# The first norm of a graph-network kernel: statistics instruction, tile by tile, x in four transfers

## Chip, cores and metric

The kernel runs on one core of one Trainium2 chip. The metric is the device time of one execution in microseconds (us), the median over several executions. TensorE is called PE, VectorE DVE, ScalarE ACT, GpSimd POOL and SyncE SP. Each engine works through its own list of instructions in order. They wait for one another by semaphores: `then_inc` on the instruction that produces, `wait_ge` ahead of the one that consumes.

## What is computed

x has 2048 rows of 256 features, adj is 2048 x 2048, and everything is float32.

```
h = maximum((x - mean(x)) / sqrt(var(x) + 1e-5), 0)          # the first norm, per row
S = adj + I;  Rf = S / rowsum(S);  Rb = S / colsum(S)[:, None]
Xf = Xb = Xa = h;  Z = 0
for s in 0, 1:
    logits = (Xa @ W1) @ W2 @ (Xa @ W3).T                     # 2048 x 2048
    A = softmax(logits over the smallest set of columns that holds 0.9 of the mass)
    Xf, Xb, Xa = Rf @ Xf, Rb @ Xb, A @ Xa
    Z += Xf @ U1[s] + Xb @ U2[s] + Xa @ U3[s]
out = x + layernorm(h + Z) * gamma + beta
```

## The kernel before

The 2048 rows are 16 tiles (`NT`) of 128 rows; a tile has its rows on the 128 partitions. Every engine's list is written out by hand, and its order is the order of the program text. The start of the kernel, on which the change works, has four stages.

**Loads.** SP issues x in two transfers of eight tiles each (1 MB), then W1, W2 and W3 (the last in two transfers), then the first two row tiles of adj.

**First norm**, on two groups of eight tiles (`LN_ROWS`). For each group `center` on DVE sums the rows, divides by 256 and subtracts the mean in place; ACT squares the centered group (`norm_squares`); `variance` on DVE sums the squares; POOL raises variance + eps to the power -0.5 (`inverse_root`); `scale` on DVE multiplies; and ACT writes `relu` of it to `hy`, which is h. In between PE makes W1 @ W2: two transposes of W1 (line 589), an ACT copy, four small matmuls (line 593), and two ACT copies (line 914) into `w12`. PE starts on these only when all of the weights have landed.

**Projections**, tile by tile. PE transposes tile t+1 of h (`transposes`, line 604), ACT copies the transposed tile to SBUF (`copy_xt`, line 925), PE multiplies it by the weights into one of two PSUM banks (`project`, line 613, eight matmuls), and DVE reads the bank in four instructions (`read_projection`, lines 1234 to 1238) as high and low parts of queries and keys. `project(t)` waits until DVE has read bank t-2. The list of PE is: transposes(0), then transposes(t+1), project(t) for each t.

**Behind the projections.** ACT copies h to its high part (line 1027, two instructions of eight tiles), then sums the keys (`sum_keys`, line 970). DVE subtracts to get the low part (`split_h`, line 1224, two instructions) and then takes the row maxima of the first logits (`row_maximum`, line 1278). PE makes the first logits (lines 710 and 711), the 32 matmuls of `key_means` (line 700), which wait for `sum_keys`, and then, tile of adj by tile, transposes of S (line 742) and the products of S with the high and low parts of h (`sh_products`, lines 751 and 752). PE waited for both low parts once, behind `key_means`.

From there on two steps of 16 tiles follow: logits, softmax, the search for the threshold of the 0.9 mass, masking, and the products. In step 1 `mask` cuts elements equal to the threshold with two `match_replace` instructions (line 1405) in every tile; a tile with more than 16 of them in some row goes through `mend`, which cuts 8 more at a time.

Of the kernel before, what the change touches and what calls it, by code (L numbers as in the profile page):

```python
# [26 lines left out]
F32 = mybir.dt.float32  # L27
# [8 lines left out]
P = 128  # L36
# [17 lines left out]
LN_ROWS = ((0, 8), (8, 16))  # L54
# [53 lines left out]
def gnn_kernel(nc, x, adj, w1, w2, w3, u1, u2, u3, gamma, beta, out):  # L108
    ctx = ExitStack()
    with ctx:  # L110
# [5 lines left out]
        def sb(name, shape, dt=F32):  # L116
            size = {F32: 4, F32R: 4, F8: 1, I32: 4}[dt]
            for d in shape[1:]:
                size *= d
            where = arena["at"]  # L120
            arena["at"] += -(-size // 32) * 32
            return at(name, shape, dt, where), where
# [32 lines left out]
        e, o = sb("e", [P, NK, N])  # L155
        squares = [at(f"squares{i}", [P, NT // 2, D], F32, o + 8192 * (i + 1)) for i in range(2)]
# [13 lines left out]
        cand, _ = sb("cand", [P, NSEG, 8])  # L170
        top, _ = sb("top", [P, NC])
# [36 lines left out]
        power, _ = sb("power", [P, NT // 2])  # L208
# [12 lines left out]
        x_loaded = [sem("x_loaded0"), sem("x_loaded1")]  # L221
# [6 lines left out]
        centered, squared, var_set, rstd_set = sem("centered"), sem("squared"), sem("var_set"), sem("rstd_set")  # L228
        normed, h_set = sem("normed"), sem("h_set")
# [84 lines left out]
        def _(sp):  # L314
            for c in range(2):
                sp.dma_start(x_in[:, 8 * c:8 * c + 8, :],
                             x[c * N // 2:(c + 1) * N // 2, :].rearrange("(t p) d -> p t d", p=P)).then_inc(x_loaded[c], 16)
            sp.dma_start(w1_in[:, :, :], w1.rearrange("(k p) a -> p k a", p=P)).then_inc(w_loaded, 16)
            sp.dma_start(w2_in[:, :], w2).then_inc(w_loaded, 16)
            for c in range(2):  # L320
                sp.dma_start(w33[:, :, c * DA:(c + 1) * DA], w3.rearrange("(k p) a -> p k a", p=P)).then_inc(w_loaded, 16)

# [52 lines left out]
        def _(pool):  # L375
# [17 lines left out]
            def inverse_root(n):  # L393
                pool.wait_ge(var_set, n + 1)
                first, last = LN_ROWS[n]
                r = rstd[:, first:last]
                pool.tensor_tensor(r, r, power[:, 0:last - first], ALU.pow).then_inc(rstd_set, 1)

            inverse_root(0)
            inverse_root(1)  # L400

# [182 lines left out]
        def _(pe):  # L584
# [14 lines left out]
            def transposes(t):  # L599
                b = t % 2  # L600
                pe.wait_ge(h_set, t // 8 + 1)
                wait(pe, xt_copied, t - 1)
                for j in range(2):
                    last = nc.tensor.transpose(trp[b][:, j * P:(j + 1) * P], hy[:, t, j * P:(j + 1) * P], ident[:, :])
                last.then_inc(staged_t, 1)
# [139 lines left out]
            def sh_products(u, half):  # L745
                if half == 0:
                    wait(pe, acc_read, u)
                pe.wait_ge(lo_done, 4 * u + 2 * half + 2)
                for b in range(NT // 2):
                    j = half * NT // 2 + b  # L750
                    nc.tensor.matmul(acc[:, :], st_hi[:, half, b, :], h_split[:, j, :], start=(j == 0), stop=False)  # L751
                    last = nc.tensor.matmul(acc[:, 0:D], st_lo[:, half, b, :], h_split[:, j, 0:D], start=False, stop=(j == NT - 1))  # L752
                last.then_inc(st_used, 1)
# [64 lines left out]
            pe.wait_ge(h_lo_set, 2)  # L818
# [81 lines left out]
        def _(act):  # L900
            relus = [0]

            def norm_squares(n, src, dst):
                first, last = LN_ROWS[n]
                act.wait_ge(centered, n + 1)
                nc.scalar.activation(dst[:, 0:last - first, :], src[:, first:last, :], ACT.Square).then_inc(squared, 1)

            norm_squares(0, x_in, squares[0])
            act.wait_ge(w1t_made, 1)
            nc.scalar.copy(w1_t[:, :, :], ms[0:DA, 0:2 * P]).then_inc(w1t_copied, 1)  # L910
            norm_squares(1, x_in, squares[1])
# [4 lines left out]
            for c in range(2):  # L916
                rows = slice(8 * c, 8 * c + 8)
                act.wait_ge(normed, c + 1)
                nc.scalar.activation(hy[:, rows, :], x_in[:, rows, :], ACT.Relu).then_inc(h_set, 1)
# [101 lines left out]
            copy_xt(0)  # L1021
            for t in range(NT):
                if t + 1 < NT:
                    copy_xt(t + 1)
            for c in range(2):
                rows = slice(8 * c, 8 * c + 8)
                nc.scalar.copy(h_split[:, rows, 0:D], hy[:, rows, :]).then_inc(h_hi_copied, 1)
# [145 lines left out]
        def _(dve):  # L1173
# [6 lines left out]
            def center(n, src):  # L1180
                first, last = LN_ROWS[n]
                view, m = src[:, first:last, :], mean[:, first:last]
                seq.step(V.tensor_reduce(m, view, AX_X, ALU.add))
                seq.step(V.tensor_scalar(m, m, 1.0 / D, None, ALU.mult))
                V.tensor_tensor(view, view, m.unsqueeze(2).to_broadcast([P, last - first, D]),
                                ALU.subtract).then_inc(centered, 1)

            def variance(n, squared_rows):
                first, last = LN_ROWS[n]
                r = rstd[:, first:last]  # L1190
                dve.wait_ge(squared, n + 1)
                seq.step(V.tensor_reduce(r, squared_rows[:, 0:last - first, :], AX_X, ALU.add))
                V.tensor_scalar(r, r, 1.0 / D, LN_EPS, ALU.mult, ALU.add).then_inc(var_set, 1)

            def scale(n, src):
                first, last = LN_ROWS[n]
                view, r = src[:, first:last, :], rstd[:, first:last]
                dve.wait_ge(rstd_set, n + 1)
                return V.tensor_tensor(view, view, r.unsqueeze(2).to_broadcast([P, last - first, D]), ALU.mult)

# [11 lines left out]
            for n in range(2):  # L1212
                dve.wait_ge(x_loaded[n], 16)
                center(n, x_in)
            for n in range(2):
                variance(n, squares[n])
            for n in range(2):
                scale(n, x_in).then_inc(normed, 1)

            def split_h():  # L1220
                for c in range(2):
                    rows = slice(8 * c, 8 * c + 8)
                    dve.wait_ge(h_hi_copied, c + 1)
                    V.tensor_tensor(h_split[:, rows, D:2 * D], hy[:, rows, :], h_split[:, rows, 0:D].bitcast(F32),
                                    ALU.subtract).then_inc(h_lo_set, 1)
# [268 lines left out]
            split_h()  # L1494
            for n in range(NT):
                row_maximum(0, n)
                if live(n - 1):
                    read_acc(0, n - 1)
                if live(n - 2):
                    read_flags(0, n - 2)  # L1500
                for j in range(4):
                    split_lo(n, j)
                if live(n - 2):
                    mask(0, n - 2)
                if live(n - 1):
                    search(0, n - 1)
# [91 lines left out]
```

## Time and profile before

| | |
|---|---|
| median of 3 runs | 960.98 us (960.57 to 961.88) |
| the profiled execution | 962.84 us, of which the span of the profile is 961.0 us |
| PE busy | 825.3 us, 86% of the span |
| DVE busy | 747.4 us, 78% |
| ACT busy | 557.6 us, 58% |
| POOL busy | 550.4 us, 57% |
| mean granted clock of PE | 0.954 of full speed |

The span goes from the first to the last instruction that the profiler recorded. Busy shares are means over stages with different limits, so what an edit is worth has to be read in its own stage; here that is the first 65 us. Matmuls of PE are pipelined, so the duration shown for one is longer than the distance to the next.

### The profile page before, as it was taken

To read this page: it belongs to the slowest core of one execution; us is meant where nothing else is said; L and a number is where in the kernel's file an instruction comes from. 1 tells how busy PE (TensorE), PEld (TensorE's weight loads), DVE (VectorE), ACT (ScalarE), POOL (GpSimd) and SP (SyncE) were. 2 spreads that over 40 slices of the span, in tenths; PEclk is the share of its full clock that TensorE was granted. 3 is DMA by queue.
4 is the path that set the end of the run, shared out by engine and by line. 5 is a ranking of instruction groups with operands and counts; after the bars stand their busy time and mean duration, and the time that the engine had idled before them with its cause. 6 is when DMAs were issued, how large, how long until landed. Compare 5 with 4: busy or idle time off the path is not lost. (4 is left out here: it accounts for less than half of the span.)

```text
span 961.0 us, 14180 instructions
## 1 busy us (share of the span) xinstructions
PE 825.3 (86%) x4326; PEld 692.6 (72%) x4326; DVE 747.4 (78%) x1950; ACT 557.6 (58%) x761; POOL 550.4 (57%) x1407
## 2 busy tenths in 40 slices
PE   0886999999999999989968598997979888969996
PEld 0775888878888777869867477776757776757775
DVE  6668899989999898624366688889798888878963
ACT  2365565666656665336866466775747767754222
POOL 3015454556544564135787658886877888775221
PEclk9978999999999999989989799998989999988999
DMA  5039666767677764000000052122222220730311
GB/s 184 1 113 269 206 201 204 217 194 239 199 194 226 195 197 132 1 1 1 1 1 1 1 193 107 51 89 89 88 88 88 89 88 2 245 117 1 120 79 65
DMA packets 25300, 109.99 MB, mean 114 GB/s; under 512 B 2944, under 2 KB 10880, under 8 KB 19072
## 3 DMA queue, kind: packets, MB, share of 16 engines
q1 hardware_dynamic: 22912, 92.23, 26.1%
q0 software_dynamic: 2304, 16.78, 9.2%
q8 instruction: 35, 0.57, 0.2%
q14 instruction: 49, 0.40, 0.1%
HBM read 73.35 MB, written 35.65 MB: 113 GB/s over the span
## 5 line engine op out<-in xcount | busy, mean ns | idle before, releaser
L1015 ACT COPY pt<-trp 128x512 f32<-128x512 f32 x128 | 72.1, 587 | 141.9 <-PE trp L786 137.2
L995 ACT ACTIVATE junk<-e,tr 128x2048 fp8e4<-128x2048 f32 x64 | 128.1, 2001 | 24.8 <-POOL tr L311 22.0
L800 PE MATMUL ms<-xa,pt 128*128 128x256 f32 x512 | 126.0, 396 | 10.9 <-ACT pt L1015 10.6
L1003 ACT ACTIVATE junk<-e,tr 128x2048 fp8e4<-128x2048 f32 x64 | 128.4, 2006 | 3.5
L800 PEld LDWEIGHTS ms<-xa,pt 128*128 128x128 f32 x512 | 98.0, 199 | 27.4 <-issue 15.0
L800 PE MATMUL ms<-hy,pt 128*128 128x256 f32 x512 | 115.9, 379 | 0.8 <-ACT pt L1015 0.8
L1300 DVE MAX8 cand<-win 128x8 f32<-128x128 f32 x512 | 105.4, 279 | 2.2
L800 PEld LDWEIGHTS ms<-hy,pt 128*128 128x128 f32 x512 | 94.8, 190 | 13.4 <-issue 1.2
L786 PE MATMUL trp<-ident,e 128*128 128x128 f32 x512 | 73.9, 285 | 35.0 <-DVE p_inv L1428 33.6
L1289 DVE SCALAR_TENSOR_TENSOR win<-e,tr 128x1024 f32<-128x1024 f32 x64 | 83.0, 1297 | 23.2 <-POOL tr L311 21.9
L786 PEld LDWEIGHTS trp<-ident,e 128*128 128x128 f32 x512 | 63.3, 147 | 47.6 <-DVE p_inv L1428 38.2
L751 PE MATMUL acc<-h_split,st_hi 128*128 128x512 f32 x256 | 96.9, 416 | 0.0
L1405 DVE MATCH_REPLACE8 e<-ties,e 128x2048 f32<-128x2048 f32 x36 | 81.9, 2276 | 0.0
L1426 DVE SCALAR_TENSOR_TENSOR e<-e,t_star 128x2048 f32<-128x2048 f32 x32 | 75.3, 2355 | 7.8 <-issue 5.7
L1278 DVE TENSOR_REDUCE neg_max<-lg 128x1 f32<-128x2048 f32 x32 | 73.0, 2280 | 9.8 <-PE lg L711 9.8
L477 POOL TENSOR_SCALAR cut<-found 128x1 f32<-128x1 f32 x32 | 13.2, 414 | 117.2 <-DVE pick L1326 103.2
L752 PE MATMUL acc<-h_split,st_lo 128*128 128x256 f32 x256 | 73.1, 286 | 0.0
L989 ACT ACTIVATE e<-lg,neg_max 128x2048 f32<-128x2048 f32 x32 | 63.2, 1976 | 8.9 <-DVE neg_max L1278 8.6
L751 PEld LDWEIGHTS acc<-h_split,st_hi 128*128 128x128 f32 x256 | 50.0, 195 | 10.6
L710 PE MATMUL lg<-k_hi,q_both 128*128 128x512 f32 x128 | 54.5, 426 | 3.0 <-DVE k_lo L1246 1.7
L1283 DVE TENSOR_TENSOR st_lo<-trp,st_hi 128x512 fp32r<-128x512 f32 x64 | 43.3, 686 | 17.7 <-ACT st_hi L982 16.8
L982 ACT CAST st_hi<-trp 128x512 fp32r<-128x512 f32 x64 | 37.4, 586 | 33.0 <-PE trp L742 31.9
(229 smaller groups left out, 2108.0 us busy)
## 6 DMA issues: line engine op xcount, KB each, us to landing
s_rows<-in_adj_dram SPq DMA_DIRECT2D x16, 1024.0 KB, 9.0
st_store<-st_hi SPq DMA_DIRECT2D x32, 512.0 KB, 3.2
st_store<-st_lo SPq DMA_DIRECT2D x32, 512.0 KB, 4.1
colacc<-in_adj_dram POOLq DMA_DIRECT2D x16, 1024.0 KB, 11.0
st_even<-st_store SPq DMA_DIRECT2D x8, 2048.0 KB, 7.7
st_odd<-st_store SPq DMA_DIRECT2D x8, 2048.0 KB, 8.1
x_in<-in_x_dram SPq DMA_DIRECT2D x2, 1024.0 KB, 7.1
x_again<-in_x_dram SPq DMA_DIRECT2D x1, 2048.0 KB, 11.3
```

The costliest lines, as they stand in the source:

```text
L751: nc.tensor.matmul(acc[:, :], st_hi[:, half, b, :], h_split[:, j, :], start=(j == 0), stop=False)
L752: last = nc.tensor.matmul(acc[:, 0:D], st_lo[:, half, b, :], h_split[:, j, 0:D], start=False, stop=(j == NT - 1))
L786: last = nc.tensor.transpose(trp[j % 2][:, b * P:(b + 1) * P], e[:, a % NK, cols], ident[:, :])
L800: last = nc.tensor.matmul(ms[:, 0:D], pt[:, j % 2, b, :], rhs[:, i, :], start=(i == 0), stop=(i == NT - 1))
L995: nc.scalar.activation(junk[:, :], e[:, k, :], ACT.Relu, bias=tr[:, k, 0:1], scale=-1.0, accum_out=gs[:, k, 0:1], saturate=False).then_inc ...
L1003: nc.scalar.activation(junk[:, :], e[:, k, :], ACT.Sign, bias=tr[:, k, 0:1], scale=-1.0, accum_out=gs[:, k, 1:2], saturate=False).then_inc ...
L1015: nc.scalar.copy(pt[:, j % 2, :, :], trp[j % 2][:, :]).then_inc(pt_copied, 1)
L1278: V.tensor_reduce(neg_max[:, k:k + 1], lg[:, :], AX_X, ALU.max, negate=True).then_inc(max_done, 1)
L1289: yield h, V.scalar_tensor_tensor(win[:, :], part, threshold, part, op, ALU.mult, accum_out=sc[:, sums + h:sums + h + 1])
L1300: last = V.max(cand[:, h * NSEG // 2 + i, :], win[:, i * P:(i + 1) * P])
L1405: yield V.match_replace(row, ties[:, 8 * i:8 * i + 8], row, 0.0)
L1426: seq.step(V.scalar_tensor_tensor(e[:, k, :], e[:, k, :], t_star[:, k:k + 1], e[:, k, :], ALU.is_ge, ALU.mult, accum_out=p_sum[:, k:k + 1]))
```

## The change

x comes in four transfers of four tiles, with W1 and W2 issued behind the first, W3 behind the second. DVE takes mean and variance of each tile with one statistics instruction (`bn_stats`) and one that combines its six numbers per row (`bn_aggr`). POOL makes, for a group of four tiles, -mean, variance + eps, its power -0.5, and -mean times that, in four instructions instead of one. ACT makes h from x tile by tile, `relu(x * rstd - mean * rstd)`, in one instruction (`first_norm`): tiles 0 and 1 among the copies of the weights, tile t+2 behind the copy of the transposed tile t. The high parts of h are made by ACT in groups of four tiles behind the copies of tiles 5, 8, 11 and 15, the low parts by DVE behind the readings of tiles 7, 10 and 13 and behind the first row maximum. `hy`, `h_split` and all that follows are otherwise as before.

```diff
-LN_ROWS = ((0, 8), (8, 16))
+LN_ROWS = ((0, 4), (4, 8), (8, 12), (12, 16))
...
         def _(sp):
-            for c in range(2):
-                sp.dma_start(x_in[:, 8 * c:8 * c + 8, :],
-                             x[c * N // 2:(c + 1) * N // 2, :].rearrange("(t p) d -> p t d", p=P)).then_inc(x_loaded[c], 16)
+            def load_x(c):
+                first, last = LN_ROWS[c]
+                sp.dma_start(x_in[:, first:last, :],
+                             x[first * P:last * P, :].rearrange("(t p) d -> p t d", p=P)).then_inc(x_loaded[c], 16)
+
+            load_x(0)
             sp.dma_start(w1_in[:, :, :], w1.rearrange("(k p) a -> p k a", p=P)).then_inc(w_loaded, 16)
             sp.dma_start(w2_in[:, :], w2).then_inc(w_loaded, 16)
+            load_x(1)
             for c in range(2):
                 sp.dma_start(w33[:, :, c * DA:(c + 1) * DA], w3.rearrange("(k p) a -> p k a", p=P)).then_inc(w_loaded, 16)
+            load_x(2)
+            load_x(3)
...
             def inverse_root(n):
-                pool.wait_ge(var_set, n + 1)
                 first, last = LN_ROWS[n]
-                r = rstd[:, first:last]
-                pool.tensor_tensor(r, r, power[:, 0:last - first], ALU.pow).then_inc(rstd_set, 1)
-
-            inverse_root(0)
-            inverse_root(1)
+                r, m = rstd[:, first:last], mean[:, first:last]
+                pool.wait_ge(var_set, last)
+                var = moments[:, first:last, 1:2].rearrange("p t a -> p (t a)")
+                seq.settle()
+                seq.mark(pool.tensor_scalar(m, moments[:, first:last, 0:1].rearrange("p t a -> p (t a)"), -1.0, None, ALU.mult))
+                seq.step(pool.tensor_scalar(r, var, 1.0, LN_EPS, ALU.mult, ALU.add))
+                seq.step(pool.tensor_tensor(r, r, power[:, 0:last - first], ALU.pow))
+                pool.tensor_tensor(m, m, r, ALU.mult).then_inc(rstd_set, 1)
+
+            for n in range(len(LN_ROWS)):
+                inverse_root(n)
...
             def transposes(t):
                 b = t % 2
-                pe.wait_ge(h_set, t // 8 + 1)
+                pe.wait_ge(h_set, t + 1)
...
             def sh_products(u, half):
                 if half == 0:
+                    pe.wait_ge(h_lo_set, 4)
                     wait(pe, acc_read, u)
...
-            pe.wait_ge(h_lo_set, 2)
...
-            norm_squares(0, x_in, squares[0])
+            def first_norm(t):
+                n = [last for _, last in LN_ROWS].index(-(-(t + 1) // 4) * 4)
+                act.wait_ge(rstd_set, n + 1)
+                nc.scalar.activation(hy[:, t, :], x_in[:, t, :], ACT.Relu, bias=mean[:, t:t + 1],
+                                     scale=rstd[:, t:t + 1]).then_inc(h_set, 1)
+
+            def split_h(first, last):
+                rows = slice(first, last)
+                act.wait_ge(h_set, last)
+                nc.scalar.copy(h_split[:, rows, 0:D], hy[:, rows, :]).then_inc(h_hi_copied, 1)
+
             act.wait_ge(w1t_made, 1)
             nc.scalar.copy(w1_t[:, :, :], ms[0:DA, 0:2 * P]).then_inc(w1t_copied, 1)
-            norm_squares(1, x_in, squares[1])
+            first_norm(0)
             act.wait_ge(w12_made, 1)
...
-            for c in range(2):
-                rows = slice(8 * c, 8 * c + 8)
-                act.wait_ge(normed, c + 1)
-                nc.scalar.activation(hy[:, rows, :], x_in[:, rows, :], ACT.Relu).then_inc(h_set, 1)
+            first_norm(1)
...
-            copy_xt(0)
             for t in range(NT):
-                if t + 1 < NT:
-                    copy_xt(t + 1)
-            for c in range(2):
-                rows = slice(8 * c, 8 * c + 8)
-                nc.scalar.copy(h_split[:, rows, 0:D], hy[:, rows, :]).then_inc(h_hi_copied, 1)
+                copy_xt(t)
+                if t + 2 < NT:
+                    first_norm(t + 2)
+                if t in (5, 8, 11):
+                    split_h(4 * (t // 3) - 4, 4 * (t // 3))
+            split_h(12, 16)
             sum_keys(0)
...
-            for n in range(2):
+            for n, (first, last) in enumerate(LN_ROWS):
                 dve.wait_ge(x_loaded[n], 16)
-                center(n, x_in)
-            for n in range(2):
-                variance(n, squares[n])
-            for n in range(2):
-                scale(n, x_in).then_inc(normed, 1)
-
-            def split_h():
-                for c in range(2):
-                    rows = slice(8 * c, 8 * c + 8)
-                    dve.wait_ge(h_hi_copied, c + 1)
-                    V.tensor_tensor(h_split[:, rows, D:2 * D], hy[:, rows, :], h_split[:, rows, 0:D].bitcast(F32),
-                                    ALU.subtract).then_inc(h_lo_set, 1)
+                for t in range(first, last):
+                    V.bn_stats(stats[:, t, :], x_in[:, t, :]).then_inc(stats_set, 1)
+                for t in range(first, last):
+                    dve.wait_ge(stats_set, t + 1)
+                    V.bn_aggr(moments[:, t, :], stats[:, t, :]).then_inc(var_set, 1)
+
+            def split_h(first, last):
+                rows = slice(first, last)
+                dve.wait_ge(h_hi_copied, last // 4)
+                V.tensor_tensor(h_split[:, rows, D:2 * D], hy[:, rows, :], h_split[:, rows, 0:D].bitcast(F32),
+                                ALU.subtract).then_inc(h_lo_set, 1)
...
             for t in range(NT):
                 read_projection(t)
-            split_h()
+                if t in (7, 10, 13):
+                    split_h(4 * (t // 3) - 8, 4 * (t // 3) - 4)
+            row_maximum(0, 0)
+            split_h(12, 16)
             for n in range(NT):
-                row_maximum(0, n)
+                if n:
+                    row_maximum(0, n)
```

## Rows read from the trace of the kernel before

**Rows 1.** Stretches: length, then busy us (instructions) by engine, granted clock, DMA.
```profile
15.00:30.00 15.00, 1.60 (x6) 1.23 (x7) 10.63 (x7) 6.58 (x7) 5.69 (x3) 1.00 0.00 0
...
30.00:50.00 20.00, 19.94 (x148) 18.30 (x146) 14.97 (x56) 5.74 (x15) 0.00 (x0) 1.00 0.00 1
```
**Rows 2.** Timeline of the start: start us, duration us, engine, line, operation.
```profile
0.73 1.28 ACT L906 ACT_TABLE_LOAD   x1 [0.73 <-PEq L1588]
...
0.73 1.07 SPq L316 DMA_DIRECT2D x_in<-in_x_dram  x2
...
4.43 1.41 SPq L321 DMA_DIRECT2D w<-in_L_gnn_W_dram  x2
...
10.90 0.61 PE L589 MATMUL ms<-ident,w_in 128*64 128x128 f32 x2 [10.90 <-DMA w<-in_L_gnn_W_dram]
...
13.69 1.11 PE L593 MATMUL acc<-w_in,w_t 64*128 64x64 f32 x4 [2.19 <-ACT w_t L910]
...
18.02 0.41 ACT L914 COPY w<-acc 128x128 f32<-128x128 f32 x2
...
18.73 1.66 POOL L397 TENSOR_TENSOR rstd<-rstd,power 128x8 f32<-128x8 f32 x1 [13.34 <-DVE rstd L1193]
...
21.05 3.61 POOL L397 TENSOR_TENSOR rstd<-rstd,power 128x8 f32<-128x8 f32 x1 [0.66 <-DVE rstd L1193]
...
25.25 1.08 PE L604 MATMUL trp<-ident,hy 128*128 128x128 f32 x4 [10.45 <-ACT hy L919]
...
29.49 2.08 PE L613 MATMUL acc<-xt_pair,w 128*128 128x128 f32 x8 [3.15 <-ACT xt_pair L925]
```
**Rows 3.** The transfers of x: from issue to landing.
```profile
DMA to landing us min/median/max: 5.9/7.1/8.4
```
**Rows 4.** The page, costliest groups: busy us, mean ns of one, idle before.
```profile
L1300 DVE MAX8 cand<-win 128x8 f32<-128x128 f32 x512 | 105.4, 279 | 2.2
```
**Rows 5.** Later instructions by line: ns min/median/max, first to last start.
```profile
L526 POOL TENSOR_TENSOR rstd<-sq_sum,power x5: 558/1078/2027, 719.3 to 955.4; 128x4 f32<-128x4 f32 x3, 128x3 f32<-128x3 f32 x1, 128x1 f32<-128x1 f32 x1
...
L1086 ACT ACTIVATE hy<-hy,sq_sum,rstd x16: 587/589/602, 741.4 to 956.3; 128x256 f32<-128x256 f32 x16
```
**Rows 6.** Timeline of the projections: PE, ACT and DVE, steady part and end.
```profile
42.55 0.29 DVE L1234 CAST q_both<-acc 128x128 fp32r<-128x128 f32 x1
...
42.66 1.13 PE L613 MATMUL ms<-xt_pair,w 128*128 128x128 f32 x8
42.70 0.37 ACT L925 COPY xt_pair<-trp 128x256 f32<-128x256 f32 x1 [0.80 <-PE trp L604]
...
43.90 0.29 DVE L1234 CAST q_both<-ms 128x128 fp32r<-128x128 f32 x1 [0.21 <-PE ms L613]
...
45.08 0.29 DVE L1234 CAST q_both<-acc 128x128 fp32r<-128x128 f32 x1
...
49.36 3.71 ACT L1027 CAST h_split<-hy 128x2048 fp32r<-128x2048 f32 x2
...
52.32 0.29 DVE L1238 TENSOR_TENSOR k_lo<-ms,k_hi 128x128 fp32r<-128x128 f32 x1
```
**Rows 7.** Timeline behind the projections.
```profile
52.65 4.49 DVE L1224 TENSOR_TENSOR h_split<-hy,h_split 128x2048 fp32r<-128x2048 f32 x2
...
52.96 1.91 ACT L970 ACTIVATE junk<-k_hi 128x2048 fp8e4<-128x2048 f32 x1
...
55.02 4.77 PE L700 MATMUL ms<-k_sum,q_both 128*128 128x1 f32 x32 [0.27 <-ACT junk L970]
...
63.83 0.78 PE L751 MATMUL acc<-h_split,st_hi 128*128 128x512 f32 x1
```
**Rows 8.** A stretch with a lower granted clock (columns as in rows 1).
```profile
59.00:61.00 2.00, 2.00 (x11) 2.00 (x12) 0.34 (x1) 0.40 (x2) 0.80 (x3) 0.50 0.00 0
```
**Rows 9.** Timeline of a mended tile in step 1, DVE.
```profile
643.07 0.29 DVE L1401 TENSOR_SCALAR ties<-count_up,cut,t_star 128x8 f32<-128x8 f32 x1 [1.45 <-issue]
...
646.20 0.29 DVE L1401 TENSOR_SCALAR ties<-count_up,cut,t_star 128x16 f32<-128x16 f32 x1 [0.41 <-issue]
```

More of the change, by code:

```diff
@@ L154, in gnn_kernel @@
         q_both, _ = sb("q_both", [P, N], F32R)
-        e, o = sb("e", [P, NK, N])
-        squares = [at(f"squares{i}", [P, NT // 2, D], F32, o + 8192 * (i + 1)) for i in range(2)]
+        e, _ = sb("e", [P, NK, N])
         win, o = sb("win", [P, N // 2])
@@ L169, in gnn_kernel @@
         ident, _ = sb("ident", [P, P])
-        cand, _ = sb("cand", [P, NSEG, 8])
-        top, _ = sb("top", [P, NC])
+        cand, o = sb("cand", [P, NSEG, 8])
+        stats = at("stats", [P, NT, 6], F32, o)
+        top, o = sb("top", [P, NC])
+        moments = at("moments", [P, NT, 2], F32, o)
         csum, _ = sb("csum", [P, NC])
@@ L207, in gnn_kernel @@
         rstd, _ = sb("rstd", [P, NT])
-        power, _ = sb("power", [P, NT // 2])
+        power, _ = sb("power", [P, 4])
         ones, _ = sb("ones", [P, 1])
@@ L220, in gnn_kernel @@
         dve_seq, pool_seq = sem("dve_seq"), sem("pool_seq")
-        x_loaded = [sem("x_loaded0"), sem("x_loaded1")]
+        x_loaded = [sem(f"x_loaded{c}") for c in range(len(LN_ROWS))]
         w_loaded, u_loaded, gb_loaded = sem("w_loaded"), sem("u_loaded"), sem("gb_loaded")
@@ L227, in gnn_kernel @@
         consts_set = sem("consts_set")
-        centered, squared, var_set, rstd_set = sem("centered"), sem("squared"), sem("var_set"), sem("rstd_set")
-        normed, h_set = sem("normed"), sem("h_set")
+        stats_set, var_set, rstd_set, h_set = sem("stats_set"), sem("var_set"), sem("rstd_set"), sem("h_set")
         w1t_made, w1t_copied, w12_made, w12_copied = sem("w1t_made"), sem("w1t_copied"), sem("w12_made"), sem("w12_copied")
@@ L901, in _ @@
             relus = [0]
[L903 to L906, printed above, removed]
-            norm_squares(0, x_in, squares[0])
+            def first_norm(t):
[7 more added lines that the diff above has]
+                nc.scalar.copy(h_split[:, rows, 0:D], hy[:, rows, :]).then_inc(h_hi_copied, 1)
             act.wait_ge(w1t_made, 1)
             nc.scalar.copy(w1_t[:, :, :], ms[0:DA, 0:2 * P]).then_inc(w1t_copied, 1)
-            norm_squares(1, x_in, squares[1])
+            first_norm(0)
             act.wait_ge(w12_made, 1)
@@ L1178, in col @@
                 return sc[:, i:i + 1]
[L1180 to L1199, printed above, removed]
             def finish(n):
```

## The prediction, on record before the changed kernel ran

> **What bounds the kernel now.** I read the table of stretches first, since the change works in the first 65 us only. Between 15 and 30 us PE is busy for 1.60 of 15 us and moves no data of its own; from 30 to 50 us it is busy for 19.94 of 20 us [rows 1]. So the head is a wait of PE for h, and then the projections run at PE's rate. The timeline says what the wait is made of. The weights land at 10.90 us and W1 @ W2 could be made then; the first transposes of h start only at 25.25 us, released by ACT's h, and the first projection at 29.49 us, released by ACT's copy, which stood behind the second half of the norm [rows 2]. The norm is thus the chain that sets the time of the first projection: landing of x, sums, centering, squares, power, scaling, relu, each over eight tiles before the next engine may begin.
>
> In the steady part of the projections two tiles take 45.08 - 42.55 = 2.53 us, 1.26 us each. Of this DVE idles 0.21 us per two tiles, and a tile that it starts without idling takes 45.08 - 43.90 = 1.18 us. PE and DVE are nearly level there: any work given to DVE shows [rows 6]. Behind the last reading (52.32 + 0.29 = 52.61 us) the order is sum of the keys on ACT at 52.96, key means on PE from 55.02 for 4.77 us, then the transposes of S; the first product with h_split comes at 63.83 us. DVE's two low parts, 52.65 to 57.14 us, run beside all of this [rows 7]. They cost nothing today.
>
> **Part one, the head.** Before, project(0) starts at 29.49 us [rows 2]. After:
>
> *Landings.* The first transfer of x lands 5.9 us after 0.73, at 6.63 us, the second 8.4 us after about 1.25, at 9.65 us [rows 2, 3]; so 1 MB takes 3.0 us. Half of the first MB comes 1.5 us earlier, at 5.1 us (bounds 5.1 and 6.63). The weights landed 10.90 - 9.65 = 1.25 us behind 2 MB of x; they now stand behind 1 MB, so 6.63 + 1.25 = 7.9 us, and with the later issue of W3 (SP begins it at 4.43 us today) I take 8.2 us; bounds 7.9 and 10.90 (no gain). The last x lands where the weights do today, about 11 us. On SP's queue two more issues of about 0.5 us each (1.07 for two [rows 2]) stand ahead of the first tiles of adj, which are wanted only behind the key means: nothing.
>
> *Statistics.* No row shows this instruction. MAX8 over 128 elements comes every 105.4 / 512 = 0.21 us [rows 4]; another 128 elements cost 0.14 us at the rate of 4.49 us for 4096 [rows 7], so 0.35 us per tile. Upper bound: two passes, 0.6 us. Combining six numbers: 0.15 us (up to the 0.29 us of a 128-wide one [rows 6]). Four tiles: 4 x 0.5 = 2.0 us (up to 3.6), so 7.1 us.
>
> *POOL.* The power over four columns took 1.08 us in the median and 2.03 at most; over one column 0.56 [rows 5]. The three instructions around it do less than a one-column power: 0.3 us each (0.56 at most). Sum 2.0 us, up to 3.7: rstd for group 0 at 9.1 us (up to 12.4 with slow statistics). Today the power over eight columns took 1.66 us beside a reduction on DVE and 3.61 us beside a two-input multiply [rows 2]. The Trainium skill, GPSIMD Engine Reference, Key points, says that POOL shares its SBUF interfaces with DVE and contends with DVE instructions that have two SBUF inputs or run in a two-port mode. The two rows agree; by that rule the statistics, with one input, leave POOL at the median, and the sum stays as it is; with the upper durations it would be 1.7 us less.
>
> *Order on PE and ACT.* Transposes of W1 8.2 to 8.8 us (0.61), ACT copy to 9.25, four matmuls 1.11 us to 10.4 us; meanwhile ACT waits for rstd until 9.1 and does first_norm(0), whose nearest form takes 0.59 us [rows 5], to 9.85. The two copies into w12 (0.41) end at 10.9. PE transposes tile 0 to 11.5 and tile 1 to 12.1; ACT does first_norm(1) to 11.5 and copy_xt(0) to 12.0. project(0) starts at 12.2 us. Behind ACT's wait for rstd stands only the copy into w12, for which PE waits: if rstd came at 12.4 us, project(0) would start at about 14.9 us. The same if the weights land at 10.90. Gain: 29.49 - 12.2 = **17.3 us** (bounds 14.5 and 17.6). DVE ends the statistics of the last group at 11 + 2.0 = 13 us, before it can read projection 0 (12.2 + 2.1), so they hide; at 3.6 us they end at 14.6 and cost 0.3.
>
> **Part two, the projections.** ACT now does copy_xt (0.37) and first_norm (0.59) in each 1.26 us [rows 5, 6]; that fits. Three high parts of four tiles (half of 3.71 / 2 us, about 1.0 each [rows 6]) stand ahead of a copy_xt which then ends some 0.1 us before PE wants it: hidden, up to 0.3 us each if not. On DVE three low parts of four tiles lie inside the loop: 4.49 / 4 = 1.12, about 1.2 us with its wait [rows 7]. What was cover is now DVE's own critical list: 3 x 1.2 = 3.6 us, less the slack of 1.26 - 1.18 = 0.08 us in each of the last eight tiles, 0.6 us. **+3.0 us** (bounds 2.4 and 4.5). What waits behind them is the reading of tiles 8, 11 and 14, and project two tiles on, for its bank.
>
> **Part three, behind.** The high parts no longer delay sum_keys (52.61 to 52.96): -0.3 us [rows 7]. The fourth low part comes behind the first row maximum, 2.1 + 2.3 + 1.2 = 5.6 us after the last reading; its user comes 11.2 us after it [rows 7]. Nothing. The POOL power groups 1 to 3 end well ahead of tiles 4, 8 and 12. What follows has only waits on other engines, so an early start is carried to the end.
>
> **Sum.** 17.3 - 3.0 + 0.3 = 14.6 us. The profiled execution took 962.84 us (span 961.0 us and 1.84 around it): 948.2 us. The median of the runs shown is 960.98, lower by 1.86: **946.4 us**.
>
> **Rivals.**
> - *The weights set the head.* SP's small transfers land as late as today (10.90). For: their landing trails their issue by over 5 us [rows 2]. Against: half as much is ahead of them. 2.7 us less: 949.1 us. The slow statistics or POOL give about the same. Chance 0.12.
> - *The low parts are absorbed.* PE, not DVE, paces the loop after all. Against: DVE idles 0.21 us per two tiles. 943.4 us. Chance 0.07.
> - *PE's clock stays at its lower level through the loop,* since PE now stops for DVE. The first eight matmuls took 2.08 us, after an idle stretch, against 1.13 later [rows 2, 6], the ratio of 1.2 to 2.4 GHz (the record shows 1.00 there); and the record has 0.50 from 59 us, in the key means, which are narrow matmuls [rows 8]. 14 tiles at 0.95 us more, with the low parts then hidden: 17.6 - 13.3 = 4.3 us gained, 956.7 us. Against: PE stays busy for over 80% of the loop. Chance 0.06.
> - *A second table load on ACT.* The one load of today (1.28 us) stands ahead of the first Square [rows 2]; now the first function is a copy, and if the set chosen for it lacks the exponential, a second load falls into the first tile of step 0, where ACT's list is full: at least 1.28 us, 947.7 us. The Trainium skill, ScalarE: Activation LUTs, What ACT_TABLE_LOAD costs, gives about 2.66 us for a change of set, which would make it 949.1 us. Chance 0.05.
> - *Slower: more mended tiles.* The new variance rounds h otherwise, and the number of equal values at a threshold could grow in step 1. A mended tile costs its extra cut, 646.20 - 643.07 = 3.1 us [rows 9]. It decides the sign from (14.6 + 1.9) / 3.1, six more mended tiles, on: about 963 us and above. Equal values by the dozen do not come from rounding, and rounding would not make so many. Chance 0.02.
>
> **Numbers.** The forecast has 0.65, the rivals 0.32; 0.03 is left for a gain that gets lost downstream (no change 0.01) or another fault. 0.2% is 1.9 us, about what a measurement of this kernel can tell from no change. From 943 (low parts absorbed) to 951 us (late weights, and 4.5 instead of 3.0 us in the loop) the range holds the forecast, absorbed, late weights and the table load, some 0.85. Faster 0.96, same 0.02, slower 0.02.
>
> **What the profile after would show.** First transposes of h near 11 us and project(0) near 12.2; weights at 8.2; statistics every 0.35 us; POOL's power near 1.1 us; steady pitch 1.26 us up to tile 7; a gap on PE of about 1 us behind tiles 7, 10 and 13, with the last reading at 52.6 - 14.3 = 38.3 us; first product with h_split near 49 us; one table load; no more mended tiles than before. The prediction fails if the head starts past 15 us, if the loop is longer by over 5 us, or if the lead at 60 us is not the lead at the end.

## The result and the profile after

The changed kernel takes 946.13 us in the median (944.79 to 950.25, 4 runs) against 961.16 us (960.57 to 961.88, 4 runs): 15.0 us less, ratio 0.9851 with the 95% interval 0.9819 to 0.9882. Forecast were 946.4 us and a range of 943 to 951. The profiled execution took 945.67 us, its span is 943.9 us.

The timeline of the changed kernel's start, which answers to [rows 2] (start us, duration us):

```profile
0.73 0.44 SPq L317 DMA_DIRECT2D x_in<-in_x_dram  x1
...
2.99 1.02 SPq L325 DMA_DIRECT2D w<-in_L_gnn_W_dram  x2
...
4.82 1.41 DVE L1208 BATCH_NORM_STATS2 stats<-x_in 128x6 f32<-128x256 f32 x4 [4.82 <-DMA x_in<-in_x_dram]
...
8.24 0.60 PE L601 MATMUL ms<-ident,w_in 128*64 128x128 f32 x2 [8.24 <-DMA w<-in_L_gnn_W_dram]
8.40 0.20 POOL L409 TENSOR_TENSOR mean<-mean,rstd 128x4 f32<-128x4 f32 x1
...
9.15 0.60 ACT L918 ACTIVATE hy<-x_in,mean,rstd 128x256 f32<-128x256 f32 x1
...
10.44 0.43 ACT L931 COPY w<-acc 128x128 f32<-128x128 f32 x2 [0.70 <-PE acc L605]
...
10.93 1.19 PE L616 MATMUL trp<-ident,hy 128*128 128x128 f32 x4 [0.52 <-ACT w L931]
...
12.08 2.07 PE L625 MATMUL acc<-xt_pair,w 128*128 128x128 f32 x8
```

x lands at 4.82 us and rstd of the first group is complete at 8.60. But ACT comes to the first tile only behind its copy of W1, which had to wait for the weights (8.24 us). The first transposes of h are released by the copy into `w12` (line 931), not by h. So in the new head the weights are what comes last, and the norm is just ahead of them. The first projection starts at 12.08 us instead of 29.49.

The new instructions, grouped by form over the first 60 us (busy us, mean ns of one | idle before):

```profile
L918 ACT ACTIVATE hy<-x_in,mean,rstd 128x256 f32<-128x256 f32 x16 | 9.7, 604 | 0.0
L1208 DVE BATCH_NORM_STATS2 stats<-x_in 128x6 f32<-128x256 f32 x16 | 5.6, 414 | 6.4 <-DMA x_in<-in_x_dram 6.4
L1216 DVE TENSOR_TENSOR h_split<-hy,h_split 128x1024 fp32r<-128x1024 f32 x4 | 4.9, 1222 | 0.1
...
L408 POOL TENSOR_TENSOR rstd<-rstd,power 128x4 f32<-128x4 f32 x4 | 4.2, 1038 | 0.3
...
L1211 DVE BATCH_NORM_AGGREGATE moments<-stats 128x2 f32<-128x6 f32 x16 | 1.4, 154 | 0.0
```

The timeline of the loop and of what stands behind it, answering to [rows 6, 7]:

```profile
17.77 1.06 PE L625 MATMUL ms<-xt_pair,w 128*128 128x128 f32 x8
...
25.22 1.22 DVE L1216 TENSOR_TENSOR h_split<-hy,h_split 128x1024 fp32r<-128x1024 f32 x1
26.36 0.28 DVE L1226 CAST q_both<-acc 128x128 fp32r<-128x128 f32 x1
...
27.64 1.13 PE L625 MATMUL acc<-xt_pair,w 128*128 128x128 f32 x8 [0.96 <-DVE k_lo L1230]
...
38.05 0.29 DVE L1230 TENSOR_TENSOR k_lo<-ms,k_hi 128x128 fp32r<-128x128 f32 x1
38.37 1.91 ACT L984 ACTIVATE junk<-k_hi 128x2048 fp8e4<-128x2048 f32 x1 [3.19 <-DVE k_lo L1230]
38.39 0.50 PE L722 MATMUL lg<-k_hi,q_both 128*128 128x512 f32 x1 [2.26 <-DVE k_lo L1230]
...
40.43 3.73 PE L712 MATMUL ms<-k_sum,q_both 128*128 128x1 f32 x32
...
47.84 0.47 PE L764 MATMUL acc<-h_split,st_hi 128*128 128x512 f32 x1
```

The low part at 25.22 us costs PE an idle of 0.96 us two projections on. The last reading ends at 38.34 us, 14.3 us ahead of before (52.61). At the first exponential the lead is 16.1 us (64.70 against 48.62), in the third tile 17.1, and at the last exponential of step 1 still 16.7 us. So something behind the projections gave another 2 us, and nothing later took the lead back. The key means show a part of it: 3.73 us here, 4.77 us before, for the same 32 matmuls. The stretches around them (length, busy us by engine, granted clock, DMA), first of the kernel before, then of the changed one:

```profile
54.00:58.00 4.00, 3.73 (x29) 3.27 (x27) 4.00 (x3) 0.97 (x2) 0.00 (x0) 0.94 0.00 0
58.00:62.00 4.00, 3.60 (x17) 3.19 (x16) 1.94 (x2) 1.13 (x3) 1.24 (x3) 0.50 0.00 0
62.00:66.00 4.00, 3.76 (x15) 3.37 (x16) 2.17 (x4) 2.59 (x4) 0.00 (x0) 0.50 0.56 221
66.00:70.00 4.00, 4.00 (x18) 3.37 (x18) 0.00 (x0) 3.97 (x5) 2.27 (x5) 0.78 0.96 334
```
```profile
40.00:44.00 4.00, 4.00 (x35) 3.65 (x34) 3.39 (x2) 0.38 (x2) 0.00 (x0) 1.00 0.02 4
44.00:48.00 4.00, 3.36 (x19) 2.85 (x19) 1.42 (x3) 1.69 (x4) 1.25 (x3) 0.57 0.00 0
48.00:52.00 4.00, 4.00 (x22) 3.28 (x21) 1.29 (x2) 4.00 (x5) 0.99 (x3) 1.00 0.99 398
```

Before, the granted clock is at 0.50 (1.2 GHz) for some 10 us, here for some 3.5 us. The experiments had to tell whether that is the change's doing.

### The profile page after: what moved, and what is told of

Its sections match the earlier page's. It is cut to its first block and busy times, and to the rows that moved or that the text cites. A ratio compares the mean times of both kernels' runs of the same rounds, so it can differ in the third digit from the quotient of the medians.

```text
span 943.9 us, 14235 instructions
## 1 busy us (share of the span) xinstructions
PE 822.7 (87%) x4326; PEld 690.1 (73%) x4326; DVE 734.8 (78%) x1972; ACT 558.3 (59%) x775; POOL 552.2 (59%) x1421
## 5 line engine op out<-in xcount | busy, mean ns | idle before, releaser
L1009 ACT ACTIVATE junk<-e,tr 128x2048 fp8e4<-128x2048 f32 x64 | 128.1, 2001 | 24.7 <-POOL tr L311 21.8
L813 PEld LDWEIGHTS ms<-xa,pt 128*128 128x128 f32 x512 | 98.1, 200 | 26.5 <-issue 14.1
L1281 DVE SCALAR_TENSOR_TENSOR win<-e,tr 128x1024 f32<-128x1024 f32 x64 | 83.0, 1297 | 23.4 <-POOL tr L311 21.8
L764 PE MATMUL acc<-h_split,st_hi 128*128 128x512 f32 x256 | 94.9, 410 | 0.0
L1115 ACT ACTIVATE y_back<-acc,d_b 128x256 f32<-128x256 f32 x16 | 7.6, 474 | 82.8 <-issue 52.3
```

The costliest lines, as they stand in the source:

```text
L813: last = nc.tensor.matmul(ms[:, 0:D], pt[:, j % 2, b, :], rhs[:, i, :], start=(i == 0), stop=(i == NT - 1))
L1009: nc.scalar.activation(junk[:, :], e[:, k, :], ACT.Relu, bias=tr[:, k, 0:1], scale=-1.0, accum_out=gs[:, k, 0:1], saturate=False).then_inc ...
L1281: yield h, V.scalar_tensor_tensor(win[:, :], part, threshold, part, op, ALU.mult, accum_out=sc[:, sums + h:sums + h + 1])
```

## The experiments

The experiments come in three groups, 1 to 4, 5 to 7 and 8 to 10, each with its own runs of the kernel before (medians 962.76, 964.34 and 961.98 us). First projection (start), last reading (end) and the stretch of lower clock behind the loop (its half microseconds below 1.00) are from one profiled execution of each; "keys to exp" is the time from the start of the key sum to the start of the second exponential, the same work for PE in all but the ninth.

| kernel | median us | ratio to before (95%) | first projection | last reading | lower clock | keys to exp |
|---|---|---|---|---|---|---|
| before | 961.16 | 1 | 29.49 | 52.61 | 57 to 68 | 24.1 |
| changed | 946.13 | 0.9851 (0.9819 to 0.9882) | 12.08 | 38.34 | 44 to 48 | 21.8 |
| 1 changed, again | 948.2 | 0.9862 (0.9841 to 0.9883) | 12.18 | 38.35 | 43.5 to 50.5 | 22.7 |
| 2 low parts behind the loop | 942.45 | 0.9791 (0.9772 to 0.9810) | 12.13 | 35.25 | 40 to 50.5 | 24.1 |
| 3 low parts in the loop, alone | 965.95 | 1.0035 (1.0010 to 1.0059) | 29.40 | 55.09 | 56 to 70 | 25.9 |
| 4 weights last | 950.73 | 0.9885 (0.9865 to 0.9905) | 14.79 | 41.02 | 46.5 to 54 | 22.5 |
| 5 two groups of eight | 953.88 | 0.9897 (0.9871 to 0.9923) | 15.44 | 41.94 | 47.5 to 55 | 22.4 |
| 6 = 2, all weights first | 947.28 | 0.9817 (0.9795 to 0.9839) | 12.93 | 36.05 | 41 to 48.5 | 22.7 |
| 7 statistics twice | 955.39 | 0.9884 (0.9850 to 0.9918) | 12.68 | 39.81 | 41 to 55 | 25.9 |
| 8 = 2, W3 ahead of the second x | 941.58 | 0.9796 (0.9779 to 0.9814) | 10.88 | 34.37 | 40 to 47 | 22.5 |
| 9 = 8, wide matmuls in the key means | 943.66 | 0.9814 (0.9800 to 0.9828) | 10.84 | 33.59 | none | 24.7 |
| 10 changed, again | 949.07 | 0.9852 (0.9831 to 0.9872) | 11.98 | 37.47 | 38.5 to 56 | 27.1 |

The last column goes by the length of the lower stretch, whichever kernel it is: 21.8 us with some 3.5 us of it, 22.4 to 22.7 with some 7 (experiments 1, 4, 5, 6 and 8), 24.1 with some 10 (before and experiment 2), 25.9 with some 14 (3 and 7) and 27.1 with some 17 (10). The 2.3 us between before and changed in this column thus go with the lower clock, and with nothing else that PE does there.

**1. The changed kernel again.** No edit.

> The changed kernel once more, unchanged, to see how much its executions differ and by what. Its first profile led the kernel before by 14.3 us at the last reading of a projection and by 17.0 us later; the difference came while the granted clock was at 0.50 (about 57.8 to 67.6 us before, 44.1 to 47.3 us after). Theory A (the length of that lower stretch varies from one execution to the next and is no part of the change): median 944.5 to 947.5 us, single executions spread over 3 us or more, and in a new profile the lower stretch has another length while the last reading is again at 38.3 us. Theory B (the change shortens it for good): every profile has about 3 us of it, the lead is 17 us again, and times lie within 1.5 us.

Five executions took 944.9 to 950.74 us, median 948.2, 0.7 us above what theory A allowed; the last reading is at 38.35 us again, and the lower clock lasts some 7 us instead of 3.5, with 0.9 us more from keys to second exponential. The length of the stretch is thus not fixed by the kernel. The 17 runs of the kernel before in that group differ in the same way by their mean granted clock, which counts every such stretch of an execution: the four with 0.956 took 960.3 to 961.4 us, the two with 0.947 took 966.7 and 966.9.

**2. Low parts behind the loop.**

```diff
             for t in range(NT):
                 read_projection(t)
-                if t in (7, 10, 13):
-                    split_h(4 * (t // 3) - 8, 4 * (t // 3) - 4)
+            split_h(0, 4)
+            split_h(4, 8)
             row_maximum(0, 0)
+            split_h(8, 12)
             split_h(12, 16)
```

> The changed kernel, but with all four low parts behind the last reading: two ahead of the first row maximum, two behind it. Theory A (the three low parts in the loop lengthen it by what they take, and behind it they are covered by the logits and key means): last reading at 38.3 - 2.9 = 35.4 us, first product with h_split as long behind it as now, time 3 us less than the changed kernel, about 943 us. Rival B (PE is the pace of the loop after all, and the low parts are in its slack): last reading at 38 us, no change of time. Rival C (behind the loop they delay the row maximum and with it the first exponential): last reading 35.4 us but the first exponential no earlier than 48.6 us.

The last reading is 3.1 us earlier (35.25), the median 5.75 us below the changed kernel in the same group: 940 to 945.1 us against 944.9 to 950.7. Theory A holds for 3.1 of them. The executions with a mean granted clock of 0.954 are about as far apart, 942.23 and 942.45 us here, 944.9 and 946.17 us in experiment 1; the rest of the difference of the medians comes with other clocks. In this profile the logits follow the last reading with 1.30 us of idle PE ahead of them, as before, where the changed kernel has 2.26:

```profile
35.31 0.50 PE L722 MATMUL lg<-k_hi,q_both 128*128 128x512 f32 x1 [1.30 <-DVE k_lo L1230]
```

**3. High and low parts moved, alone,** in the kernel before (the edit to `split_h`, `row_maximum` and the wait in `sh_products` as in the change, with the high parts behind the copies of tiles 5, 8, 11 and 15).

> The kernel before, with only the high and low parts of h moved as in the change (high parts on ACT behind the copies of tiles 5, 8, 11, 15, low parts on DVE behind the readings of tiles 7, 10, 13 and behind the first row maximum); norm and loads as before. Theory A: loop 2.9 us longer, sum of keys 0.3 us closer behind it: 961.2 + 2.6 = 963.8 us, last reading at 52.6 + 2.9 = 55.5 us. Rival B (moving them is what shortened the stretch of lower clock): last reading 55.5 us but a time of 961 us or less.

+2.5 us at the last reading, +3.2 us in the median: this part of the change by itself makes the kernel slower, by a ratio of 1.0035. Its stretch of lower clock is the longer one. The last reading moved by less than the 2.9 us that were expected because of something ahead of the low parts: the second projection took 1.42 us in this profile and 1.91 us in that of the kernel before. The cost of the low parts shows without this in the time from the start of the fourth projection to the end of the last reading. The kernel before starts the fourth projection here:

```profile
35.10 1.13 PE L613 MATMUL ms<-xt_pair,w 128*128 128x128 f32 x8
```

and ends the last reading at 52.61, 17.51 us later. It is 17.51 us in all five profiles without low parts in the loop (before, 2, 6, 8, 9) and 20.56 to 20.58 us in all seven with them (in the timeline of the changed kernel from 17.77 to 38.34).

**4. Weights behind all of x.**

The edit in short; `(W1, W2)` and `(W3, two transfers)` stand for the lines that issue these weights:

```diff
             load_x(0)
-            (W1, W2)
             load_x(1)
-            (W3, two transfers)
             load_x(2)
             load_x(3)
+            (W1, W2)
+            (W3, two transfers)
```

> The changed kernel with the weights issued behind all four transfers of x. Theory A (the landing of the weights sets the head): weights at 10.9 us, first projection at 12.1 + 2.7 = 14.8 us, time 2.7 us above the changed kernel, about 948.8 us. Rival B (the statistics and POOL set it): rstd is ready at 8.6 us in both, so the first projection moves by less than 1 us and the time by as much.

First projection 14.79 us, 2.7 later, and the last reading 2.7 later; the median is 2.5 us above experiment 1. POOL had rstd ready at 8.53 us, while ACT was still waiting for the transposes of W1. Theory A holds: the landing of the weights sets the head.

**5. Two groups of eight with the new instructions.** `LN_ROWS = ((0, 8), (8, 16))`, x in two transfers, W1 and W2 behind the first, W3 behind the second, `power` eight wide.

> The changed kernel with its new instructions (statistics, four on POOL, relu tile by tile on ACT), but x again in two transfers of eight tiles and the statistics in two groups of eight; W1 and W2 still behind the first transfer, W3 behind the second. Theory A (the shorter chain per group gives the larger part of the head's gain, the four transfers and small groups the rest): first x at 6.6 us, eight statistics 3.4 us, POOL 2.6 us, rstd at 12.7 us, first projection at about 15 us, 2.9 us behind the changed kernel's 12.1; about 949 us. Rival B (the four transfers carry the gain): first projection past 20 us, over 954 us. Rival C (the weights set the head in any case): weights near 10.9 us, first projection 14.8 us, so the size of the groups gives nothing of its own; told from A by whether ACT waits for rstd or for the copy of W1 last.

```profile
10.52 1.67 POOL L406 TENSOR_TENSOR rstd<-rstd,power 128x8 f32<-128x8 f32 x1
...
11.59 0.61 PE L599 MATMUL ms<-ident,w_in 128*64 128x128 f32 x2 [11.59 <-DMA w<-in_L_gnn_W_dram]
...
12.24 0.36 ACT L925 COPY w_t<-ms 64x256 f32<-64x256 f32 x1 [10.23 <-PE ms L599]
12.27 0.21 POOL L407 TENSOR_TENSOR mean<-mean,rstd 128x8 f32<-128x8 f32 x1
...
12.51 0.60 ACT L916 ACTIVATE hy<-x_in,mean,rstd 128x256 f32<-128x256 f32 x1
```

ACT's copy of W1 ends at 12.60 us and rstd is complete at 12.48: the two are level, and A and C can't be told apart. What it settles: of the 17.4 us that the head gained, 14.1 come with the shorter chain of instructions and the tiles one by one on ACT (29.49 to 15.44), 3.4 with transfers and groups of half the size and the earlier weights that go with them. Experiment 4, with four groups but late weights, started at 14.79 us, so 2.7 of these 3.4 us are the landing of the weights. Rival B falls.

**6. All weights ahead of x,** with the low parts of experiment 2.

> The kernel of the second experiment (all low parts behind the loop), with all weights issued ahead of x. Theory A (with four groups the weights and rstd are nearly level): weights near 5.5 us, first x about 1 us later than now (5.8 us), rstd at 9.6 us, first projection at 11.4 us or so instead of 12.1; time 0.5 to 1 us less than the second experiment. Rival B (the landing of x sets it and loses as much as the weights gain): first projection at 12 us or later, no gain.

```profile
5.44 0.63 PE L601 MATMUL ms<-ident,w_in 128*64 128x128 f32 x2 [5.44 <-POOL ident L395]
...
6.99 1.41 DVE L1208 BATCH_NORM_STATS2 stats<-x_in 128x6 f32<-128x256 f32 x4 [6.99 <-DMA x_in<-in_x_dram]
...
10.57 0.20 POOL L409 TENSOR_TENSOR mean<-mean,rstd 128x4 f32<-128x4 f32 x1
...
10.81 0.60 ACT L918 ACTIVATE hy<-x_in,mean,rstd 128x256 f32<-128x256 f32 x1 [4.33 <-POOL mean L409]
11.31 0.41 ACT L931 COPY w<-acc 128x128 f32<-128x128 f32 x2
```

The 0.2 MB of weights ahead of it delay the first x by 2.2 us, not 1: SP issues x at 2.96 instead of 0.73 us. Rival B holds, and the stall stands in ACT's list: the copy into `w12` could be made from 7.6 us on and waits behind first_norm(0). The first projection starts 0.8 us later than in experiment 2. The two medians are of different groups; the intervals of the ratios (0.9817 and 0.9791) overlap.

**7. Statistics twice.** A second `bn_stats` of each tile into a spare buffer.

> The changed kernel with every statistics instruction issued twice, the first time into a spare buffer: 16 x 0.35 = 5.6 us more on DVE ahead of the readings. Theory A (the statistics hide beside landings and weights with about 1 us to spare, since DVE has no reading to do before 14.2 us): rstd of the first group 1.4 us later but still hidden behind the weights within 0.2 us, last statistics at 17.5 instead of 13.1 us, first reading at 17.5 us, last reading 2.5 to 3.3 us later, about 949 us. Rival B (their cost is on the path in full): last reading 5.6 us later. Rival C (the landing of the last x covers more): under 1 us.

```profile
16.53 0.37 DVE L1213 BATCH_NORM_AGGREGATE moments<-stats 128x2 f32<-128x6 f32 x4
16.81 0.26 DVE L1228 CAST q_both<-acc 128x128 fp32r<-128x128 f32 x1
```

5.2 us more of DVE moved the first reading from 14.19 to 16.81 us, but the last one by only 1.5 us, 0.6 of which the head has (the weights landed at 8.84 us). That is less than either A or B said: the first two projections take PE about 2.1 us each (2.07 and 1.91 for the eight matmuls), which leaves DVE the time to catch up. The statistics had 1.1 us to spare ahead of the first reading, and more behind it. The ratio of 0.9884 against 0.985 to 0.986 of the changed kernel is 2 to 3 us; the lower clock of this profile (41 to 55 us) has its part in that, and of its lead over the kernel before another 4.6 us are lost in step 1 (12.4 us at the last exponential of step 0, 7.8 at that of step 1).

**8. W3 ahead of the second x.** As experiment 2, with SP's list x, W1, W2, W3, x, x, x.

> The kernel of the second experiment (low parts behind the loop) with the two transfers of W3 ahead of the second x instead of behind it; the first x stays first. Theory A (the head is set by the last weight, 8.2 us, and rstd at 8.6 us has 1.8 us to spare ahead of the copies into w12): weights near 7 us, rstd unchanged, first projection near 11 us, 1 us earlier than 12.1; time 1 us less than the second experiment, 941.5 us. Rival B (as in the experiment with all weights first, the weights land no sooner than SP issues them and the small rows are slow): first projection at 12 us, no gain.

```profile
4.94 1.41 DVE L1208 BATCH_NORM_STATS2 stats<-x_in 128x6 f32<-128x256 f32 x4 [4.94 <-DMA x_in<-in_x_dram]
...
7.01 0.61 PE L601 MATMUL ms<-ident,w_in 128*64 128x128 f32 x2 [7.01 <-DMA w<-in_L_gnn_W_dram]
...
8.52 0.20 POOL L409 TENSOR_TENSOR mean<-mean,rstd 128x4 f32<-128x4 f32 x1
...
9.26 0.41 ACT L931 COPY w<-acc 128x128 f32<-128x128 f32 x2
...
10.88 2.07 PE L625 MATMUL acc<-xt_pair,w 128*128 128x128 f32 x8
```

First projection at 10.88 us, 1.2 earlier, and now rstd (8.72) and the weights are level. 941.58 us in the median (940.87 to 943.87): 20.4 us less than the kernel before and 7.5 us less than the changed kernel in the same group. This version beats both. That it also beats experiment 2 is shown by its profile alone, 1.2 us at the first projection and 0.9 at the last reading: the ratios to the kernel before, 0.9796 and 0.9791, don't tell the two apart.

**9. Wide matmuls among the key means.** As experiment 8, with one line in the loop of `key_means` in step 0; its result is not used.

```diff
                 for u in range(NT):
+                    if s == 0:
+                        nc.tensor.matmul(trp[1][:, :], q_both[:, u * P:(u + 1) * P], k_hi[:, 0:512], start=True, stop=True)
                     last = nc.tensor.matmul(ms[:, u:u + 1], ...)
```

> The kernel of the eighth experiment with, in step 0, one wide matmul (512 columns, its result is not used) ahead of each of the 16 groups of the key means. It costs 16 x 0.23 = 3.7 us of PE where the key means are on the path. Theory A (the narrow key means make the granted clock fall to 0.50 and are what differs from execution to execution): the clock stays at 1.00 from the first logits to the first product, sum of keys to second exponential takes about 21 + 3.7 us in every profile, the spread of times and the share of low clock shrink. Rival B (PE's idle stretches between the last projection, the logits and the transposes of S do it): the clock falls as before and the time is 3.7 us above the eighth experiment.

The stretches of this kernel, then those of experiment 10 (the changed kernel):

```profile
36.00:40.00 4.00, 4.00 (x28) 3.66 (x27) 4.00 (x3) 0.00 (x0) 0.00 (x0) 1.00 0.01 4
40.00:44.00 4.00, 4.00 (x29) 3.50 (x28) 0.45 (x1) 0.56 (x2) 0.49 (x2) 1.00 0.00 0
44.00:48.00 4.00, 2.94 (x20) 2.56 (x20) 2.58 (x4) 2.94 (x5) 0.76 (x2) 1.00 0.40 163
```
```profile
36.00:40.00 4.00, 2.47 (x8) 1.95 (x9) 1.37 (x5) 2.00 (x2) 0.00 (x0) 0.81 0.00 0
40.00:44.00 4.00, 4.00 (x20) 3.90 (x19) 3.36 (x2) 0.00 (x0) 0.00 (x0) 0.50 0.02 4
44.00:48.00 4.00, 4.00 (x20) 4.00 (x21) 0.07 (x1) 0.18 (x1) 0.44 (x2) 0.50 0.00 0
48.00:52.00 4.00, 3.36 (x16) 2.75 (x15) 2.04 (x3) 2.18 (x4) 0.81 (x2) 0.50 0.22 88
52.00:56.00 4.00, 4.00 (x15) 3.38 (x15) 0.72 (x2) 4.00 (x5) 1.22 (x4) 0.55 1.00 402
```

With wide matmuls between the narrow ones the granted clock stays at 1.00, 24.7 us pass from keys to the second exponential, just 21 + 3.7, and the five times lie within 2.0 us (943.51 to 945.51), against 3.0 us in experiment 8 and 4.3 in 10. PE's idle ahead of the logits is there as before (1.30 us). This is what theory A expects, and rival B does not. It shows, in one profile, that with wide matmuls there the clock stays up, and makes the narrow key means the likely cause of the lower clock where it falls during or behind them; as the filler also adds 3.7 us of work, it is not the proof of it. They are not the only cause: in experiments 3, 7 and 10 it fell before they began. It costs 2.1 us in the median all the same, as the filler is dearer than what it saves in the middling execution.

**10. The changed kernel once more,** beside 8 and 9.

> The changed kernel, unchanged, on the same chip as the eighth and ninth experiments, so that these have it beside them. Last reading at 38.3 us again; with the change's kernels of one chip compared, 14.3 us ahead of the kernel before at that point and 13 to 17 us in the medians, depending on the length of the stretches of lower clock; the eighth experiment is 4.1 us ahead of it.

Median 949.07 us, ratio 0.9852, as in the first measurement. The last reading is at 37.47, not 38.3 us, since the second projection took 1.22 us here and 1.91 us in the first profile:

```profile
14.28 1.22 PE L625 MATMUL ms<-xt_pair,w 128*128 128x128 f32 x8
```

The clock falls at 38.5 us, in the first logits and ahead of the key means, and comes back at 56: 27.1 us from keys to exponential, 5.3 more than in the first profile of the same kernel.

## Why the prediction was right

**The head.** Its terms can be read off the profile after: weights 8.24 us (forecast 8.2), statistics 1.41 us for four (1.4) and 0.36 for combining four (0.6), first x 4.82 (5.1), rstd 8.60 (9.1), power 1.04 (1.08), first_norm 0.60 (0.59), first projection 12.08 (12.2). The chain to rstd was put 0.5 us too long, which cost nothing, as the weights came last. That the weights and not the norm set it was said in the working, and experiments 4 and 8 show it from both sides: +2.7 us and -1.2 us as the weights land 2.7 us later and 1.2 us earlier. The upper bounds (two passes, a power of 2.03 us) did not occur; with the two-input instructions of DVE gone from the norm all four powers took 1.04 us. At equal width, eight columns, the power took 1.67 us beside the statistics and again beside an idle DVE (experiment 5), and 3.61 us beside the two-input multiply, in the kernel before and in experiment 3. That is where the rule on shared interfaces from the Trainium skill (GPSIMD Engine Reference, Key points) would have them. There is one table load, at 0.73 us, so the price for a change of set in the Trainium skill (ScalarE: Activation LUTs, What ACT_TABLE_LOAD costs) was not paid; the rival falls.

**The loop.** From the first projection to the last reading it was 23.12 us and is 26.26: +3.1 us for a forecast of 3.0. Experiment 2 takes it back (-3.1 at the last reading), and experiment 3 pays it alone (+2.5; from the fourth projection on the cost is 3.06 us in every profile). PE's waits are the gap of 0.96 us two projections after the first and the second low part, and 2.26 instead of 1.30 us ahead of the logits for the third. The high parts on ACT stay hidden; PE waits for no copy behind them. The rival that the low parts are absorbed falls, as does the one of a loop at low clock: 1.12 us for eight matmuls to its end.

**Behind.** The key sum starts 0.03 us behind the last reading instead of 0.35: the 0.3 us.

**Carried to the end.** The sum to this point is 14.6 us. That an early start is kept is best seen in experiment 2, whose lower stretch is as long as that of the kernel before: the lead is 17.4 us at the last reading and 17.3 us at the last exponential of step 1. The medians of the changed kernel give 15.0, 14.6 (962.76 - 948.2) and 12.9 (961.98 - 949.07) in the three comparisons. The profile's 17.1 us of span contains luck with the clock. No more tiles are mended: step 1 has 36 `match_replace` instructions in both profiles, 32 and four more, so that rival falls too.

**What it had not seen.** The step "what follows has only waits on other engines, so an early start is carried to the end" took the stretch of lower clock [rows 8] for the same in both kernels. It is not even the same in two executions: 4, 7 and 17.5 us in three profiles of the changed kernel, worth up to 5.3 us. It is not the only such place: each of the twelve profiles has 13 to 15 further stretches at the lower clock, and those of experiments 3, 6, 7 and 9 lose 2.0 to 4.6 us in step 1 against the kernel before, where the other seven move by at most 0.5 us. The single times of the changed kernel spread by about 6 us, and this is the reason why the agreement of the medians to 0.3 us is better than the working deserves. The low parts seem to have a second price there. In the four profiles of a kernel without them in the loop in which the clock fell (before, 2, 6, 8) it did so over 4 us behind the last reading. In the seven with them it fell as late in four (changed, 1, 4, 5) and within 1.5 us in three (3, 7, 10), all three of which have the longest times from keys to exponential, 25.9 to 27.1 us; in all seven PE idles for 0.96 us twice in the loop and for 2.26 instead of 1.30 us ahead of the logits. That would account for experiment 2 gaining 5.75 us in the median where 3.1 were its own. It is a count of profiles, not shown by an edit that changes the idle alone.

## What to carry to other kernels

Rebuild a serial head from its landings: list for each engine what it waits for last, and look at the order of small transfers as closely as at the arithmetic; here half a MB ahead of the last weights was worth 1.2 us at the first projection. Work moved out of a hidden place into a loop is priced at the loop's level of slack (0.08 us a tile), not at zero, even if it looks like smoothing: in this change it gave back 3 of 17 us. And if a result depends on a stretch that PE runs at one of two clocks, compare stretches of the trace that the clock leaves alone before medians of five. The last reading was equal within 0.01 us in two profiles of the changed kernel and 0.9 us earlier in the third; the time from the fourth projection to the last reading was equal within 0.01 us in all three.

## What the runs showed of the hardware

The statistics instruction takes 0.33 us per further tile of 128 x 256 float32 (1.41 us for four, 414 ns for one), the combining one 154 ns (0.36 us for four), so mean and variance of a tile cost less than half a microsecond of DVE. A relu with scale and bias per partition over 128 x 256 takes 604 ns on ACT, where the plain copy of the same shape out of PSUM takes 370. A power over eight columns takes POOL 1.67 us beside the statistics and 3.61 us beside a two-input multiply of DVE. The two transfers of W3 took SP 1.02 us to issue behind one MB of x and 2.45 us behind two MB (experiment 5), and the weights landed at 8.24 and 11.59 us. And the granted clock of PE, which fell to 0.50 during or right behind the 32 matmuls of one column in eight profiles and ahead of them in three, stayed at 1.00 through this stretch in the one profile in which a 512-column matmul stood ahead of each group.
